# Squares of q and k on ScalarE, and softmax sums on VectorE, in the first cross attention of a decoder

### What is the reference?

```python
def rmsnorm(x, g, eps=1e-05):
    var = jnp.mean(jnp.square(x), axis=-1, keepdims=True)
    return x * jax.lax.rsqrt(var + eps) * g
...
q = (hidden_states @ Wq).reshape(B, Sq, H, D)
k = (encoder_hidden_states @ Wk).reshape(B, Skv, H, D)
v = (encoder_hidden_states @ Wv).reshape(B, Skv, H, D)
q = rmsnorm(q, gq)
k = rmsnorm(k, gk)
scores = jnp.einsum('bqhd,bkhd->bhqk', q, k) * scale
attn = jax.nn.softmax(scores, axis=-1)
out = jnp.einsum('bhqk,bkhd->bqhd', attn, v)
out = out.reshape(B, Sq, H * D)
return out @ Wo
```

### Which lines change?

ScalarE reads each PSUM bank of k and q twice, once for the copy and once for the squares, and the bank is released after the second. VectorE sums the squares of four heads with one reduction in place of four multiply-and-sum operations. The exponentials no longer accumulate their sums; VectorE sums the probabilities with a reduction ahead of the reciprocal. The two tiles of squares take the place of one scratch tile.

```diff
--- before.py
+++ after.py
@@ -709,7 +709,7 @@
             k_tok, q_tok, kT, qT, prob, probT, oT = (pair() for _ in range(7))
             ctx_sb = w(CD)
             ctxT = w(P)
-            junk = w(T4, "p (h n) -> p h n", h=QUAD)
+            sq_k, sq_q = (w(T4, "p (h n) -> p h n", h=QUAD) for _ in range(2))
             ssq_k, ssq_q, msq_k, msq_q, rk, rq, mx, nmx, z, rz = (w(H) for _ in range(10))
             b_k, b_q, b_S, b_kT, b_qT, b_pT, b_oT, b_y = 0, 1, 2, 3, 4, 5, 6, bank[7]
             quad = lambda q: slice(QUAD * q, QUAD * q + QUAD)
@@ -726,6 +726,7 @@
             folded, fold_sb, setup = sem("folded"), sem("fold_sb"), sem("setup")
             ctx_in, ctxT_in = sem("ctx_in"), sem("ctxT_in")
             h_hi, h_lo, wq_cut = sem("h_high"), sem("h_low"), sem("wq_cut")
+            k_square, q_square, z_sum = sem("k_square"), sem("q_square"), sem("z_sum")
             k_ps, k_sb, k_sum, k_ms, k_r, k_n, kT_ps, kT_sb = (sem(n) for n in ("k", "k_sb", "k_sum", "k_ms", "k_r", "k_n", "kT", "kT_sb"))
             q_ps, q_sb, q_sum, q_ms, q_r, qT_ps, qT_sb = (sem(n) for n in ("q", "q_sb", "q_sum", "q_ms", "q_r", "qT", "qT_sb"))
             S_ps, S_max, S_neg, S_exp = sem("S"), sem("S_max"), sem("S_neg"), sem("S_exp")
@@ -759,13 +760,13 @@
                 def project_k(n, q):
                     if q == 0:
                         pe.wait_ge(ctxT_in, 16 * n + 16)
-                    pe.wait_ge(k_sb, NQ * n + q)
+                    pe.wait_ge(k_square, NQ * n + q)
                     nc.tensor.matmul(bank[b_k][:, :], ctxT, wk2[:, q * T4:(q + 1) * T4], start=True, stop=True).then_inc(k_ps, 1)
 
                 def project_q(n, q):
                     if q == 0:
                         pe.wait_ge(h_lo, n + 1)
-                    pe.wait_ge(q_sb, NQ * n + q)
+                    pe.wait_ge(q_square, NQ * n + q)
                     terms = [(part, wt, k) for part, wt in ((0, wq_hi), (0, wq_lo), (1, wq_hi)) for k in range(KD)]
                     for j, (part, wt, k) in enumerate(terms):
                         m = nc.tensor.matmul(bank[b_q][:, :], hp[:, part, k, :], wt[:, k, q * T4:(q + 1) * T4],
@@ -850,12 +851,15 @@
                     wait_past(act, kT_ps, NQ * n + q - 1)
                     act.wait_ge(k_ps, NQ * n + q + 1)
                     nc.scalar.activation(k_tok[:, q % 2], bank_q[b_k], ACT.Copy).then_inc(k_sb, 1)
+                    act.wait_ge(k_sum, NQ * n + q)
+                    nc.scalar.activation(sq_k, bank_q[b_k], ACT.Square).then_inc(k_square, 1)
 
                 def copy_q(n, q):
                     wait_past(act, qT_ps, NQ * n + q - 1)
-                    wait_past(act, q_sum, NQ * n + q - 1)
                     act.wait_ge(q_ps, NQ * n + q + 1)
                     nc.scalar.activation(q_tok[:, q % 2], bank_q[b_q], ACT.Copy).then_inc(q_sb, 1)
+                    act.wait_ge(q_sum, NQ * n + q)
+                    nc.scalar.activation(sq_q, bank_q[b_q], ACT.Square).then_inc(q_square, 1)
 
                 def copy_qT(n, q):
                     wait_past(act, S_ps, NQ * n + q - 1)
@@ -868,7 +872,7 @@
                     for h in range(QUAD):
                         g = QUAD * q + h
                         a = nc.scalar.activation(prob[:, q % 2, h, :], bank[b_S][:, h * P:h * P + P], ACT.Exp, bias=nmx[:, g:g + 1],
-                                                 scale=rq[:, g:g + 1], accum_out=z[:, g:g + 1])
+                                                 scale=rq[:, g:g + 1])
                     a.then_inc(S_exp, 1)
 
                 def copy_oT(n, q):
@@ -903,17 +907,10 @@
                     dve.wait_ge(wq_cut, q + 1)
                     nc.vector.tensor_tensor(wq_lo[:, :, cols], wq2[:, :, cols], f32(wq_hi[:, :, cols]), ALU.subtract).then_inc(wq_cut, 1)
 
-                def sum_squares(src, ssq, done, q):
-                    for h in range(QUAD):
-                        v = src[:, q % 2, h, :]
-                        t = nc.vector.tensor_tensor_reduce(junk[:, h, :], v, v, 1.0, 0.0, ALU.mult, ALU.add,
-                                                           ssq[:, QUAD * q + h:QUAD * q + h + 1])
-                    t.then_inc(done, 1)
-
                 def sum_k(n, q):
                     dve.wait_ge(q_ms, NQ * n + q)
-                    dve.wait_ge(k_sb, NQ * n + q + 1)
-                    sum_squares(k_tok, ssq_k, k_sum, q)
+                    dve.wait_ge(k_square, NQ * n + q + 1)
+                    nc.vector.tensor_reduce(ssq_k[:, quad(q)], sq_k, AX_X, ALU.add).then_inc(k_sum, 1)
 
                 def mean_k(n, q):
                     dve.wait_ge(k_r, NQ * n + q)
@@ -922,8 +919,8 @@
 
                 def sum_q(n, q):
                     dve.wait_ge(k_ms, NQ * n + q + 1)
-                    dve.wait_ge(q_sb, NQ * n + q + 1)
-                    sum_squares(q_tok, ssq_q, q_sum, q)
+                    dve.wait_ge(q_square, NQ * n + q + 1)
+                    nc.vector.tensor_reduce(ssq_q[:, quad(q)], sq_q, AX_X, ALU.add).then_inc(q_sum, 1)
 
                 def mean_q(n, q):
 
@@ -950,8 +947,10 @@
                                                    op0=ALU.mult, op1=ALU.mult).then_inc(S_neg, 1)
 
                 def invert(n, q):
+                    dve.wait_ge(S_exp, NQ * n + q + 1)
+                    nc.vector.tensor_reduce(z[:, quad(q)], prob[:, q % 2], AX_X, ALU.add).then_inc(z_sum, 1)
                     wait_past(dve, p_norm, NQ * n + q - 3)
-                    dve.wait_ge(S_exp, NQ * n + q + 1)
+                    dve.wait_ge(z_sum, NQ * n + q + 1)
                     nc.vector.reciprocal(rz[:, quad(q)], z[:, quad(q)]).then_inc(z_inv, 1)
 
                 def copy_pT(n, q):
```

### What does the profiler show before the change?

The page is one execution under the profiler, slowest core; times in us unless marked ns, Lnnn a source line. Parts: engine busy times, 40 slices in busy tenths (PEclk is TensorE's granted clock), DMA queues, the critical chain, the costliest instruction groups (busy, mean ns, idle before and its releaser), DMA issues. The chain is left out here.

```text
span 1561.1 us, 27098 instructions
## 1 busy us (share of the span) xinstructions
PE 1398.2 (90%) x7494; PEld 1108.2 (71%) x7494; DVE 1022.9 (66%) x3423; ACT 746.8 (48%) x2170; POOL 612.2 (39%) x592
## 2 busy tenths in 40 slices
PE   3887899999999999799799999799999999886793
PEld 1565677777777776688577777578888888674682
DVE  4786678788787886678577777444545455453354
ACT  3333565656566664564445544455555545320230
POOL 3342566566666664254233332021212122207353
PEclk9999999999999999899899999799999999978896
DMA  7002000000000000100400000560000000002455
GB/s 266 1 0 85 3 8 4 5 5 3 5 5 3 5 5 3 36 1 1 136 1 0 0 0 0 159 226 1 14 1 15 1 1 1 1 1 95 132 164 207
DMA packets 55455, 62.46 MB, mean 40 GB/s; under 512 B 4560, under 2 KB 50768, under 8 KB 54864
## 3 DMA queue, kind: packets, MB, share of 16 engines
q1 hardware_dynamic: 51536, 50.95, 10.0%
q0 software_dynamic: 3840, 10.56, 1.9%
HBM read 48.84 MB, written 19.04 MB: 43 GB/s over the span
## 5 line engine op out<-in xcount | busy, mean ns | idle before, releaser
L909 DVE CUSTOM_DVE_ANT_0 work<-work 128x128 f32<-128x128 f32 x512 | 133.1, 313 | 57.6 <-ACT work L852 46.1
L1947 POOL TENSOR_TENSOR arena_odd<-arena_odd,work 128x512 f32<-128x512 f32 x64 | 66.5, 1039 | 246.0 <-DVE work L1902 246.0
L1832 ACT ACTIVATE arena_odd<-arena_odd,work 128x128 f32<-128x128 f32 x256 | 99.6, 390 | 117.9 <-DVE work L1893 117.9
L870 ACT ACTIVATE work<-bank,work 128x128 f32<-128x128 f32 x256 | 113.7, 454 | 54.1 <-DVE work L949 54.1
L250 POOL TENSOR_TENSOR rstd<-var,neg_half 128x1 f32<-128x1 f32 x64 | 37.5, 586 | 217.4 <-DVE var L239 217.4
L1779 PE MATMUL bank<-work,arena_odd 128*128 128x256 f32 x512 | 121.2, 379 | 1.4 <-ACT arena_odd L1839 1.4
L818 PE MATMUL bank<-work 128*128 128x256 f32 x512 | 121.2, 380 | 0.7 <-ACT work L877 0.7
L777 PE MATMUL bank<-ident,work 128*128 128x128 f32 x768 | 105.7, 273 | 10.6 <-POOL work L1051 6.8
L1779 PEld LDWEIGHTS bank<-work,arena_odd 128*128 128x128 f32 x512 | 96.3, 189 | 17.4 <-ACT arena_odd L1839 2.7
L1746 PE MATMUL bank<-h_parts,fold_qk_parts 128*128 128x512 f32 x384 | 104.0, 407 | 3.9 <-DVE h_parts L1877 3.9
L771 PE MATMUL bank<-wq_high_and_h 128*128 128x512 f32 x256 | 105.3, 492 | 0.0
(11 more groups left out here) (286 smaller groups left out, 3583.9 us busy)
## 6 DMA issues: line engine op xcount, KB each, us to landing
h_rows<-in_pad_rows SPq DMA_DIRECT2D x1, 6240.0 KB, 25.4
work<-h_rows SPq DMA_DIRECT2D x12, 520.0 KB, 3.8
x_resid<-in_x SPq DMA_DIRECT2D x4, 512.0 KB, 5.5
arena_even<-in_L_xattn_Wq SPq DMA_DIRECT2D x1, 2048.0 KB, 11.9
arena_even<-in_L_xattn_Wo SPq DMA_DIRECT2D x1, 2048.0 KB, 19.5
arena_odd<-in_L_ffn_w_gate_up SPq DMA_DIRECT2D x1, 2048.0 KB, 8.5
arena_odd<-in_wqT SPq DMA_DIRECT2D x1, 2048.0 KB, 7.9
arena_odd<-in_L_xattn_Wo SPq DMA_DIRECT2D x1, 2048.0 KB, 11.4
```

The source lines that it names most:

```text
L870: a = nc.scalar.activation(prob[:, q % 2, h, :], bank[b_S][:, h * P:h * P + P], ACT.Exp, bias=nmx[:, g:g + 1], scale=rq[:, g:g + 1], accum ...
L909: t = nc.vector.tensor_tensor_reduce(junk[:, h, :], v, v, 1.0, 0.0, ALU.mult, ALU.add, ssq[:, QUAD * q + h:QUAD * q + h + 1])
L1832: a = nc.scalar.activation(prob[:, u % 4, h, :], prob[:, u % 4, h, :], ACT.Exp, bias=nmx[:, u % 4, h:h + 1], accum_out=z[:, u % 4, h:h + 1])
```

### What were the times without the change?

| what | value |
|---|---|
| median of three runs | 1563.07 us |
| the profiled execution's own time | 1562.88 us |
| span of its profile | 1561.1 us |
| TensorE matmul busy | 1398.2 us (90%) |
| VectorE busy | 1022.9 us (66%) |
| ScalarE busy | 746.8 us (48%) |
| GpSimd busy | 612.2 us (39%) |
| mean granted TensorE clock | 0.957 |

### What happened to the run time?

New time over old: 1.0035, so close to no change.

The kernel became slower: 1568.99 us (median of seven runs, 1568.85 to 1572.32) beside 1563.93 us of the kernel before on the same chips, a ratio of 1.0035 with a 95% interval of 1.0024 to 1.0047. The profiled execution took 1568.95 us, with a span of 1567.1 us.

A forecast was written before the change was run, and what follows sets the result against it. TensorE was taken as the bound: 5.2 us of named waits plus about as much hidden gave a ceiling of some 10 us. With most of the rest lost in slack, about 4 us saved gave 1559 us, range 1550 to 1570.

The forecast's parts named there:

- That TensorE sets the pace, and only what it waits for can be won: Between about 150 and 610 us, TensorE's matmuls fill 19.83 of 20 us; savings come only from its waits, ceiling some 10 us.
- the 5.2 us that the prediction named: TensorE's traced wait in 440 us, all before the transposes of k, which come after GpSimd's norm of k.
- That VectorE is relieved, since it loses 2.5 us per group of four heads and gains 2.1 us: VectorE loses eight multiply-and-sums of 313 ns, about 2.5 us, and gains three sums of 685 ns, 2.1 us.
- That the path of k is even in length, and the wait before its transposes shrinks: Before k's transposes: four sums (1.25 us) become square and one sum (0.6 + 0.69 us); the named wait shrinks.
- That the exponentials end earlier without accumulator reads: ScalarE loses four accumulator reads of 199 ns, partly overlapped; exponentials end earlier and the copy of k after them starts earlier.
- That the softmax sum's 0.7 us mostly vanishes into slack: The sum puts 0.7 us between exponentials and reciprocal, ahead of scaling and transposes of p; most of this was expected to vanish.
- The other side: Where VectorE quantises and updates x, p's scaling is late: 0.3 plus 0.2 us, 16 times, about 1571 us; slower: 0.24.

### Why was the prediction wrong?

**The outcome and its cause.** The kernel became 0.35% slower because, in one turn of the loop in four, the new softmax sum on VectorE stands between the exponentials and the scaling of the probabilities p, and VectorE, which also updates the residual and takes its statistics in that turn, has no room there. With the squares alone the kernel took 1560.39 us; with the whole change 1568.99; with the whole change less that one sum in that one turn 1563.74; less a sum in another turn 1569.28. So the squares gave about 4 us, as much as was forecast for the whole, and the softmax sums took about 9 us from it.

**That TensorE sets the pace, and only what it waits for can be won.** Right: the stage went from 469.9 to 474.9 us, and most of the difference sits in the one turn in which TensorE waits, 7.38 to 7.65 us. But the 5.2 us that the prediction named as the wait to be won were misread. In the kernel before, 4.1 us of them were two waits in the first sequences (160 to 200 us), and such waits stayed with the change (3.6 us in two). From 200 to 600 us the same row has 1.1 us, and what could be won there shows at the weight loads instead, 0.51 to 0.54 us once a sequence (kernel before: 160 to 200 us, then 200 to 600 us twice):

```profile
PE bank L777 <- POOL work L1051: 4.1, 2, 2.1
...
PE bank L777 <- POOL work L1051: 1.1, 7, 0.2
...
PEld bank L777 <- issue: 9.3, 26, 0.5
```

With the squares alone 0.8 of these 9.3 us were left.

**That VectorE is relieved, since it loses 2.5 us per group of four heads and gains 2.1 us.** Mis-sized. The 2.5 us are eight times the mean length of one multiply-and-sum, 313 ns, but these overlap: the busy time of their row, 127.9 us for 492, gives 2.1 us for eight, no more than three sums take. VectorE's busy time (third in the row) from 160 to 600 us, before, with the squares alone, and after:

```profile
160.00:600.00 440.00, 433.85 (x2344) 338.18 (x2343) 350.12 (x1699) 267.30 (x762) 269.88 (x260) 1.00 0.02 5
160.00:600.00 440.00, 437.02 (x2355) 342.38 (x2356) 303.38 (x840) 325.13 (x887) 267.95 (x261) 0.99 0.02 5
160.00:600.00 440.00, 430.63 (x2324) 335.69 (x2324) 347.29 (x895) 307.46 (x636) 264.46 (x258) 1.00 0.02 5
```

The squares freed 46.7 us, and the softmax sums took 43.9 of them back.

**That the path of k is even in length, and the wait before its transposes shrinks.** Right in direction, for a reason that was only half seen. With the squares alone that turn fell from 7.38 to 7.04 us, with no wait left in it. Counted by length the paths are even; but before, the first multiply-and-sum of k was held up by GpSimd's scaling of p (it started at 404.64, took 0.89 us instead of 0.28, and that scaling ran to 405.38), while the reduction takes 0.69 us under the same scaling. The root of k began 3.64 us into the turn instead of 4.10.

**That the exponentials end earlier without accumulator reads.** True, and of no use in that turn. Four of them take 1.50 us instead of about 1.86 us (402.69 to 404.55 with the squares alone), but the sum of their results started at 405.97, 1.14 us after they ended at 404.83: VectorE had only just quantised, and was updating x, taking statistics and evicting k.

**That the softmax sum's 0.7 us mostly vanishes into slack.** This is the step that failed. The slack was the room between the end of the scaling of p and the loads of its transposes. In that turn it was 0.48 us before (405.38 to 405.86). The change put 1.04 us on the scaling: the sum moved the reciprocal by 0.78 us (405.97 to 406.75), and VectorE reached that place 0.24 us later (the eviction of k began 1.32 us into the turn instead of 1.08). Most of these 0.24 us come with the squares, which alone put it at 1.24; that the sum of q now waits for q's square on ScalarE, 24.4 us in 61 quads, is the likely reason. 1.04 less 0.48 is 0.56, and TensorE's wait was 0.57 us. The saving on k (0.54 to 0.19 us) gave back 0.35. The turn grew by 0.27 us net. Between the first and the last projection of k there are fifteen such turns, which grew by 3.7 us in all; the other turns grew by 0.4 us. Another 0.9 us is at the end of the stage, where the last matmul of the output comes 20.6 us after the last of k's projection, instead of 19.7.

**The other side.** The prediction named this very way and put it at 1571 us, with a chance of a quarter for a slower kernel. Its 0.3 us for one turn in four came out as 0.27; the 0.2 us more behind it did not, the next turn growing by 0.05. The timeline of before held the number that decides between the two, 0.48 us of slack against 0.7 us of new work; the average busy share of VectorE, 17.23 of 20 us, hid it.

**Order or amount of VectorE's work.** With the statistics of the residual moved behind the softmax sum, TensorE no longer waited for the scaling of p in that turn, but for that of k; the turn took 7.46 us and the kernel 1569.37 us. The sum of k began 3.24 us into the turn with the move and without it, and 2.60 us with the squares alone. So the order was worth 0.19 us of that turn, and the amount of VectorE work ahead of the sum of k was the greater part.

### What carries over to other kernels?

A step that lies between two engines' work must be held against the slack of the turn in which the engine is fullest, read from the timeline as the gap between the end of one step and the start of the one that needs it; a mean over turns hides it. When a change has two halves, price them apart: here one was worth 4 us, and the other cost 9 on top of it and 30 by itself. A sum that an engine makes on the side (0.1 us per exponential on ScalarE) can be cheaper than a separate one on another engine that has time on average but not in the turn that counts.

### What did the runs show of the hardware?

VectorE's multiply-and-sum, with two operands in SBUF, was held until GpSimd's scaling ended: 0.86 us beside 0.28 us for the one right after it. The reduction, with one, took 685 to 687 ns in each of 61 cases, also under that scaling. The Trainium skill ("SBUF — State Buffer", section "SBUF: two separate sides") says that VectorE and GpSimd share a pair of ports as an exclusive lock, which a VectorE operation with two inputs in SBUF takes against a GpSimd operation that reads SBUF; the trace agrees, with these numbers. The number of operands is not all: in the kernel after, a VectorE operation on 128x4 elements with one operand (L929, at 410.09) took 0.59 us instead of 0.16 and ended with GpSimd's scaling of k. With the softmax sums added to the old kernel the late scaling of p so delayed the sum of k as well, and they cost 30 us there, over three times the 8.6 us that they cost on top of the squares. How much of the 30 us is this hold was not measured by itself.
